# Four lists of operations for the graph layer of an eight-core attention and graph kernel

## The edit

In the graph layer the loops over steps give way to one written list of operations per engine. In these lists the operations of a unit stand in another order, with more of the next units' work between those of a job.

- The maxima and exponentials signal per graph (per map) instead of per pair.
- The gates go to a tile of their own, `gated`, and no longer overwrite the exponentials.
- ScalarE's exponentials have no accumulator (except in the last half). GpSimd folds each half's 128 columns in three additions to 16, and VectorE reduces these to the row sums.
- ScalarE alone copies the transposed gates out, both banks in one instruction of 128x1024.
- The last unit's second half goes graph by graph, from maxima to store, with five idle products on TensorE ahead of its transposes.
- At the start the load of WV no longer comes with WO and comes ahead of the mask, ScalarE makes the high part of WQ, and the first operations are reordered.

```diff
         head_sq = per_stream("head_sq", [P, GB * GH])
+        gated_all = sb("gated_all", [P, 2, GB * 4 * N])
...
-        raw_q_loaded, raw_k_loaded = sem("raw_q_loaded"), sem("raw_k_loaded")
+        raw_q_loaded, raw_k_loaded, raw_v_loaded = sem("raw_q_loaded"), sem("raw_k_loaded"), sem("raw_v_loaded")
...
             load_x(0, 0)
             sp.dma_start(raw_w[:, WQ], attn_w[0, WQ].rearrange("(c p) o -> p c o", p=P)).then_inc(raw_q_loaded, 16)
             sp.dma_start(raw_w[:, WK], attn_w[0, WK].rearrange("(c p) o -> p c o", p=P)).then_inc(raw_k_loaded, 16)
+            sp.dma_start(raw_w[:, WV], attn_w[0, WV].rearrange("(c p) o -> p c o", p=P)).then_inc(raw_v_loaded, 16)
             load_mask(0, 0)
-            sp.dma_start(raw_w[:, WV:WO + 1], attn_w[0, WV:WO + 1].rearrange("m (c p) o -> p m c o", p=P)) \
-              .then_inc(raw_loaded, 16)
             load_x(0, 1)
             load_mask(0, 1)
+            sp.dma_start(raw_w[:, WO], attn_w[0, WO].rearrange("(c p) o -> p c o", p=P)).then_inc(raw_loaded, 16)
...
+            def row_fold(u, half):
+
+                job = 2 * u + half
+                pool.wait_ge(job_exp, GB * 4 * (job + 1))
+                if job > 1:
+                    pool.wait_ge(row_sum_ready, job - 1)
+                p = job_probs[half].rearrange("p b r j -> p (b r) j")
+                n = N // 2
+                pool.tensor_tensor(fold[:, half], p[:, :, 0:n], p[:, :, n:N], ALU.add).then_inc(fold_step, 1)
+                for step in range(1, 3):
+                    n //= 2
+                    pool.wait_ge(fold_step, 3 * job + step)
+                    pool.tensor_tensor(fold[:, half, :, 0:n], fold[:, half, :, 0:n], fold[:, half, :, n:2 * n], ALU.add) \
+                        .then_inc(fold_step, 1)
 
...
+                normalised(2)
+                output_sum(0)
+                squares(3)
+                row_fold(1, 1)
+                norm_rows(LAST, 1)
+                normalised(3)
+                row_fold(2, 0)
+                squares(4)
+                output_sum(1)
+                norm_rows(ATTN_ITS, 0)
+                row_fold(2, 1)
+                normalised(4)
...
-                            last = transpose_half(0, 2, b * 4 + r, job_probs[half][:, b, r], a)
+                            last = transpose_half(0, 2, b * 4 + r, gated[half][:, b, r], a)
                 last.then_inc(gates_psum, 1)
 
...
+            def transpose_last_gates(b):
+
+                bank = 2 - 2 * b
+                pe.wait_ge(job_gate, 8 * LAST_UNIT + 4 + 4 * (b + 1))
+                if b == 0:
+                    pe.wait_ge(gates_high_ready, 2 * LAST_UNIT + 1)
+                else:
+                    pe.wait_ge(g_q_ready, LAST_UNIT + 1)
+                    pe.wait_ge(g_k_ready, LAST_UNIT + 1)
+                for r in range(4):
+                    for a in range(2):
+                        last = transpose_half(0, bank, r, job_probs[1][:, b, r], a)
+                last.then_inc(gates_psum, 1)
+
+            def last_values(b):
+
+                pe.wait_ge(gates_low_ready, 1 + b)
+                pe.wait_ge(gates_high_ready, 2 * LAST_UNIT + 2 + b)
+                for half in range(DC):
+                    for r in range(4):
+                        v = (4 * half + r) * DK
+                        last = pe.matmul(WORK[r * DK:(r + 1) * DK, 2 + b, half * N:(half + 1) * N],
+                                         map_value[LAST_UNIT % 3][:, b, 1, v:v + DK],
+                                         gates_t[1][half][:, b * 4 + r, :], start=True, stop=True)
+                last.then_inc(g_out_psum, 1)
+
...
+            def keep_busy(count):
+
+                idle_products(0, 0, count)
+
+            def keep_busy_first(count):
+
+                pe.wait_ge(g_q_ready, LAST_UNIT + 1)
+                idle_products(0, 0, count)
+
...
+            pe.wait_ge(const_ready, 1)
+            zero_products(1, WK1, 4)
+            pe.wait_ge(const_ready, 3)
+            transpose_x(0, 0)
             idle_products(1, WK1, 3)
-            transpose_x(0, 0)
-            idle_products(1, WK1, 2)
             credit(pe, scores_psum)
             idle_products(1, WK1, 2)
-            credit(pe, *pt_psum, o_psum, wo_psum)
+            credit(pe, *pt_psum, o_psum, wo_psum, q_psum, k_psum)
             idle_products(1, WK1, 1)
             project_q(0, 0, 0)
             project_k(0, 0, 0)
+            transpose_x(0, 1)
             project_v(0, 0, 0)
-            credit(pe, q_psum, k_psum)
-            transpose_x(0, 1)
             scores(0, 0)
             project_q(0, 1, 0)
...
+                transpose_n(3)
+                graph_project_q(4)
+                graph_project_k(4)
+                transpose_gates(2, 0)
+                job(3, 0)
+                graph_transpose_x(5)
+                transpose_gates(2, 1)
+                graph_map_value(5, 0)
+                gated_values(2)
+                job(3, 1)
+                transpose_out(2)
+                graph_map_value(5, 1)
+                transpose_n(4)
+                graph_project_q(5)
+                transpose_gates(3, 0)
+                job(4, 0)
...
+                transpose_last_gates(1)
+                last_values(0)
+                last_values(1)
+                transpose_last_out(0)
+                transpose_last_out(1)
+
+            graph_layer()
...
             def graph_exps(u, half, r):
 
                 h = 4 * half + r
-                act.wait_ge(job_max, 8 * u + h + 1)
+                done = GB * (8 * u + h)
                 for b in range(GB):
-                    last = act.activation(job_probs[half][:, b, r], job_probs[half][:, b, r], ACT.Exp, scale=-1.0,
-                                          bias=neg_max[half][:, b * 4 + r:b * 4 + r + 1],
-                                          accum_out=row_sum[u % 2][:, b, h:h + 1])
-                last.then_inc(job_exp, 1)
+                    if r == 0:
+                        act.wait_ge(job_max, done + b + 1)
+                    elif b == 0:
+                        act.wait_ge(job_max, done + GB)
+                    act.activation(job_probs[half][:, b, r], job_probs[half][:, b, r], ACT.Exp, scale=-1.0,
+                                   bias=neg_max[half][:, b * 4 + r:b * 4 + r + 1]).then_inc(job_exp, 1)
+
+            def gates_both(u, half):
+
+                act.wait_ge(gates_psum, 2 * u + half + 1)
+                act.activation(halves(flat_gates[u % 2][half]), WORK[:, 2:4, :].rearrange("p a (g i) -> p a g i", i=HP),
+                               ACT.Copy).then_inc(gates_high_ready, 1)
 
...
+            def last_exps(b, r):
+
+                act.wait_ge(job_max, GB * (8 * LAST_UNIT + 4) + b * 4 + r + 1)
+                act.activation(job_probs[1][:, b, r], job_probs[1][:, b, r], ACT.Exp, scale=-1.0,
+                               bias=neg_max[1][:, b * 4 + r:b * 4 + r + 1],
+                               accum_out=row_sum[1][:, b, 4 + r:5 + r]).then_inc(job_exp, 1)
+
+            def last_gates_high(b):
+
+                act.wait_ge(gates_psum, 2 * LAST_UNIT + 2 + b)
+                act.activation(halves(flat_gates[1][1])[:, 1, b * 4:(b + 1) * 4],
+                               WORK[:, 3 - 2 * b, 0:GB * P].rearrange("p (g i) -> p g i", i=HP), ACT.Copy) \
+                   .then_inc(gates_high_ready, 1)
+
...
+            split_halves_hi(0, 0)
+            act.wait_ge(raw_q_loaded, 16)
+            act.activation(w_part[HI][:, WQ], raw_w[:, WQ], ACT.Copy).then_inc(w_hi_ready, 1)
+            q_out(0, 0)
+            k_out(0, 0)
+            split_halves_hi(0, 1)
+            exps(0, 0, 0)
+            exps(0, 0, 1)
+            v_out(0, 0)
+            k_out(0, 1)
             attention(None, 0, 1)
...
+                graph_exps(2, 1, 3)
+                graph_q(4)
+                graph_k(4)
+                gates_both(2, 0)
+                graph_xt_hi(5)
+                graph_exps(3, 0, 0)
+                gates_both(2, 1)
+                graph_exps(3, 0, 1)
+                graph_exps(3, 0, 2)
+                graph_exps(3, 0, 3)
+                inverse_norms(4)
+                out_copy(2)
+                graph_exps(3, 1, 0)
+                graph_exps(3, 1, 1)
+                graph_exps(3, 1, 2)
+                graph_n(4)
+                graph_exps(3, 1, 3)
+                graph_q(5)
...
                     dve.wait_ge(job_psum, 2 * u + half + 1)
                     if u > 0:
                         dve.wait_ge(gates_psum, 2 * (u - 1) + half + 1)
+                        dve.wait_ge(fold_step, 3 * (2 * (u - 1) + half) + 1)
                     else:
                         dve.wait_ge(pt_psum[1][half], LAST + FULL)
                 for b in range(GB):
-                    last = dve.tensor_tensor_reduce(job_probs[half][:, b, r], SCORE[:, r, b * N:(b + 1) * N],
-                                                    graph_mask[:, t, s, b], 1.0, FAR, ALU.add, ALU.min,
```

(244 more changed lines are left out.)

531 lines of the change are left out of this document (390 added, 141 removed).

## The computation

```python
m = embs @ map_w.T + map_b
sem = heads(m)
n = sem / maximum(norm(sem), 1e-8)
cos_adj = (einsum('bhsd,bhtd->bhst', n, n) * ~sm) > 0.1
q, k = heads(m @ q_w.T + q_b), heads(m @ k_w.T + k_b)
p_attn = softmax(where(sm, -1e10, q @ k.T / sqrt(32))) * keep
adj = cos_adj * p_attn
sem_h = heads(embs @ gcn_map_w.T + gcn_map_b)
out = relu((adj @ sem_h) @ gcn_W.T / (adj.sum(-1) + 1.0))
x = layernorm(x + out)
```

## The kernel as it stood

| what | value |
|---|---|
| time, median of 3 runs | 383.7 us (382.59 to 383.78) |
| profiled execution: time, span of the slowest core | 384.0 us, 382.2 us |
| spans of the 8 cores | 379.3 to 382.2 us |
| TensorE (PE) busy | 332.0 us, 87% |
| VectorE (DVE) busy | 273.3 us, 72% |
| ScalarE (ACT) busy | 253.4 us, 66% |
| GpSimd (POOL) busy | 143.9 us, 38% |
| a GpSimd product of 128x512 (line 380, square) | 1042 ns |
| chain of work that ended last | PE 75%, ACT 10%, DVE 9% |

### Its profile

The page is one execution under the profiler, slowest core; times in us unless marked ns, Lnnn a source line. Parts: engine busy times, 40 slices in busy tenths (PEclk is TensorE's granted clock), DMA queues, the critical chain, the costliest instruction groups (busy, mean ns, idle before and its releaser), DMA issues.

```text
span 382.2 us, 11341 instructions; the slowest of 8 cores (379.3 to 382.2 us)
## 1 busy us (share of the span) xinstructions
PE 332.0 (87%) x4028; PEld 301.5 (79%) x4028; DVE 273.3 (72%) x1312; ACT 253.4 (66%) x941; POOL 143.9 (38%) x211
## 2 busy tenths in 40 slices
PE   7799999999999999999999987778879779775551
PEld 6699999999999999999999966566767667664440
DVE  3567888776788876766776673288879888885654
ACT  1486776777787777776767762288668776784441
POOL 1244665444466564423352433013223152251111
PEclk9999999999999999999999998899989899995565
DMA  7910000040000005000000000000000000000001
GB/s 183 256 47 2 2 1 3 2 126 2 3 2 3 2 3 169 2 0 3 3 2 2 3 2 2 2 0 3 3 2 30 2 31 2 30 29 14 17 27 55
DMA packets 11959, 10.17 MB, mean 27 GB/s; under 512 B 2944, under 2 KB 11904, under 8 KB 11904
## 3 DMA queue, kind: packets, MB, share of 16 engines
q1 hardware_dynamic: 11904, 9.46, 8.5%
HBM read 7.36 MB, written 2.10 MB: 25 GB/s over the span
## 4 chain that ended last, share of the span: by engine, by line
PE 75%; ACT 10%; DVE 9%; issue 2%; DMA 2%; SPq 0%; DVEq 0%; ACTq 0%
PE psum L439 44%; PE psum L471 7%; ACT probs_all L976 7%; PE psum L538 6%; PE psum L694 6%; PE psum L515 6%; PE psum L725 3%; DMA raw_w<-in_attn_w 2%; DVE probs_all L1253 2%; DVE bn L1122 2%; DVE scaled L1283 1%; PE psum L735 1%; DVE probs_all L1242 1%; PE psum L555 1%; DVE mean_var L1127 1%
## 5 line engine op out<-in xcount | busy, mean ns | idle before, releaser
L976 ACT ACTIVATE probs_all<-probs_all,neg_max 128x128 f32<-128x128 f32 x128 | 50.0, 395 | 38.4 <-DVE neg_max L1242 38.4
L862 ACT ACTIVATE probs_all<-probs_all,neg_max 128x128 f32<-128x128 f32 x192 | 74.1, 389 | 1.6 <-DVE neg_max L1082 1.6
L323 POOL TENSOR_TENSOR probs_all<-probs_all,rcp 128x512 f32<-128x512 f32 x24 | 25.0, 1042 | 91.2 <-DVE rcp L1092 91.2
L344 POOL TENSOR_SCALAR x_rows<-y_sum,neg_mean,rstd 128x256 f32<-128x256 f32 x62 | 39.1, 639 | 36.1 <-ACT rstd L888 35.4
L1082 DVE CUSTOM_DVE_ANT_0 probs_all<-psum,attn_mask 128x128 f32<-128x128 f32 x192 | 42.3, 286 | 0.0
L1242 DVE CUSTOM_DVE_ANT_0 probs_all<-psum,graph_mask 128x128 f32<-128x128 f32 x128 | 29.4, 286 | 13.1 <-PE psum L694 13.1
L862 ACT ACTIVATION_READ_ACCUMULATOR probs_all<-probs_all,neg_max 128x1 f32 x192 | 36.2, 188 | 0.0
L879 ACT ACTIVATE ot_hi<-psum 128x512 fp32r<-128x512 f32 x24 | 14.3, 597 | 32.2 <-PE psum L538 32.2
L471 PE MATMUL psum<-ident,probs_all 64*128 64x64 f32 x640 | 29.9, 238 | 4.9 <-ACT probs_t_all L984 3.9
L332 POOL TENSOR_TENSOR x_keep<-x_rows,bias_rows 128x512 f32<-128x512 f32 x24 | 31.3, 1302 | 4.8 <-DMA bias_rows<-in_attn_bo 3.2
L1101 DVE COPY probs_t_all<-psum 128x512 f32<-128x512 f32 x24 | 16.6, 691 | 23.0 <-PE psum L471 23.0
(11 more groups left out here) (120 smaller groups left out, 1013.5 us busy)
## 6 DMA issues: line engine op xcount, KB each, us to landing
x_rows<-in_x SPq DMA_DIRECT2D x8, 256.0 KB, 5.4
raw_w<-in_attn_w SPq DMA_DIRECT2D x2, 1024.0 KB, 8.0
out<-x_rows SPq DMA_DIRECT2D x8, 256.0 KB, 2.1
raw_w<-in_gcn_w SPq DMA_DIRECT2D x1, 1024.0 KB, 7.1
raw_w<-in_attn_w SPq DMA_DIRECT2D x2, 256.0 KB, 4.3
raw_w<-in_attn_w SPq DMA_DIRECT2D x1, 512.0 KB, 8.0
bias_rows<-in_attn_bo SPq DMA_DIRECT2D x3, 128.0 KB, 4.0
mask_words<-in_adj SPq DMA_DIRECT2D x8, 32.0 KB, 5.5
```

The source lines that it names most:

```text
L344: last = pool.tensor_scalar(x_rows[:, it % NT, s, b], y_sum[s][:, b * D:(b + 1) * D], neg_mean[s][:, b:b + 1], rstd[s][:, b:b + 1], ALU.ad ...
L862: last = act.activation(probs[s][:, b, h, :], probs[s][:, b, h, :], ACT.Exp, scale=-1.0, bias=neg_max[s][:, b * H + h:b * H + h + 1], accu ...
L976: last = act.activation(job_probs[half][:, b, r], job_probs[half][:, b, r], ACT.Exp, scale=-1.0, bias=neg_max[half][:, b * 4 + r:b * 4 + r ...
```

## Forecast, written ahead of the run

The prediction took VectorE to set the pace, busy 13.1 us of a 14.9 us step. Savings of 12 us in seven steps, 5 in the tail, 2 at the entry and 1 at the start made 20: 383.7 to 364 us, range 353 to 377.

## On the chip

The edit saved 8.0% of the run time.

The changed kernel takes 0.920 of the time before (95% interval 0.917 to 0.923), about 353 us instead of 383.7. The profiled execution took 352.5 us, with a span of 350.8 us on the slowest core (348.4 to 350.8 us over the eight) against 382.2 us. Busy times on that core: TensorE 325.7 us (93%), VectorE 266.9 (76%), ScalarE 250.0 (71%), GpSimd 179.0 (51%).

What follows compares the result with a forecast made beforehand.

Steps and rivals of the forecast that it cites:

- The pace of the full steps: Seven steps of the graph layer: each unit takes about 13.2 us instead of 14.9, 1.7 us less, 12 us in all.
- The entry into the graph layer: The 25.0 us entry into the graph layer, with TensorE busy 18.7: should give about 2 us.
- The tail: Last 31.0 us, from 351.2 us on: the last unit's serial chain overlaps once split by graph, giving 5 us.
- The start: The start of the kernel: should give about 1 us.
- The way to slower: Graph layer: GpSimd's folds delay normalised rows or slow VectorE; units gain 0.5 us, tail's gain lost, 388 us; slower: chance 0.08.

## Review

### Why the direction was right and the size too small

The prediction said 364 us, 20 us less, with a range down to 353; measured were about 353, some 31 less, at the edge of that range.

**The main cause: the order of the operations.** With the new order alone, and the old division of labour, the median core took 359.1 us instead of 380.0; with the new division of labour alone 373.2; with both 349.2. So some 21 of 31 us belong to the order, 7 to the division of labour in the old order, and 10 to it in the new one, where VectorE hardly waits any more. The order here is the whole of the new lists, with signals per graph and the last unit split by graph; the signals were not measured apart. Its gain lies mostly outside the full steps: about 9 us at the entry into the graph layer, about 8 from the last unit's first job to the end, and only 4.9 in the seven steps between (medians of the cores, which do not add up exactly). In these steps the division of labour alone gave more, 7.0 us, and both together 13.2.

**The pace of the full steps.** The prediction's sum gave 12 us for the seven steps, and 13.0 were measured, but the reason was only half right and the nearness is in part luck. It took VectorE for the engine that sets the pace, counted 0.9 us per unit of work off VectorE and 0.8 of waits saved by the new order, for which it gave no working; it saw 1.4 us per unit of accumulator reads leave ScalarE, and put nothing of that into the step. In the kernel before, VectorE did not set the pace alone: with the new division of labour alone its work fell from 13.1 to 12.1 us per step, but the time from a unit's first job to its second stayed at 9.3 us (9.2 before), because the chain there runs through the other units' work; only the way from the second job to the next unit's first fell, from 5.7 us to 4.9.

Of the division of labour it was the reads that counted. With the accumulators alone put back into the changed kernel, it became 8 us slower while VectorE had no more to do. The exponentials, with their reads, then make up 27 us of the chain of waits of the seven steps; without the reads they make up 8, and VectorE's extrema and gates take their place. Exponentials in a row start 0.39 us apart with the read and 0.29 without; for eight in each of fifteen halves that is an estimate of 11 us, of which 7.6 showed in the half steps (104.3 and 96.7 us), so the reads do not count in full in every half. The copies taken off VectorE were worth about 2 us.

**The entry into the graph layer.** The prediction put 2 us on it, from a busy share of 18.7 in 25.0 us; 8.7 were measured on the cores profiled. This was the term most in error. It had not asked what stood ahead of the first job: in the kernel before, TensorE transposed the second unit's input, waited for it to be split and made both its map and value products, part of them at half clock, before the first unit's job could start. The last operand of that job was ready at 240.8 us and the job started at 246.9; in the changed kernel it was ready at 237.7 and the job started at 238.3. With the old order of the entry put back the first job started 7.4 us later, and the end came 7.0 us later (medians of the cores).

**The tail.** 5 us were forecast from the last unit's first job to the end, from splitting the last unit by graph, and 9.7 measured. The split gave about 4: with the last unit whole, 19.0 us passed from the last job to the end instead of 15.4. The other 5.3 lie between the last unit's two jobs (10.7 us before, 5.4 after). The output rows of the unit before had stood there ahead of the last gates; with them put behind these gates in the kernel before, the stretch still took 8.9 us. TensorE's clock there was 0.50 before and 0.98 after. What each is worth was not measured.

**The start.** 1 us was forecast and 0.3 measured: the attention layers' last projections of q, k and v end at 218.0 us instead of 218.3 (medians).

**The way to slower** was that GpSimd's list would hold up the next job or slow VectorE. GpSimd is busy in 7.6 to 9.9 us of the steps from the third unit's on, where about 9 were forecast. From the first job to the end the others waited for it less than 2 us in all: 1.1 us for normalised rows, 0.5 us for the last folds. VectorE was slowed where its operations on two SBUF tensors fell on one of GpSimd's: by 3.4 us in all in the graph layer, 0.86 of it in one product ahead of the first job and the rest in 128x16 additions and products (one took 0.92 us instead of 0.18 behind a fold); in the kernel before the like cost 2.4 us. So this rival's mechanism was there, and its net price was about 1 us of VectorE's time. With the new division of labour alone the kernel was 6 us faster, not slower.

**The clock** was in no term of the sum. In the kernel before, of two like steps one took 14.9 us with the granted clock at 1.00 and another 15.9 with it at 0.89; in the changed kernel the full steps show 1.00, and in the two steps shown TensorE is busy 90% of the time instead of 81%. Part of the gain is therefore likely the clock's. This share was not measured by itself.

**Still open:** which links of the order carry its gain in the full steps. As a whole the new lists even out the two halves of a step: with them alone, from a unit's first job to its second 7.2 us pass instead of 9.2, and from there to the next unit's first 6.6 instead of 5.7. The most visible link, the gates of a first job waiting behind the output rows of the unit before, was not enough: turned round alone in the kernel before, it made it 4% slower, because the work put off came to stand ahead of the next job's extrema, and ScalarE's own list still held the last exponentials back.

### What to carry to other kernels

In a pipeline of several in-order engines, price an order by the chain from one use of the scarce buffer to the next: here 9.2 us of the 14.9 us step went by between two jobs, with other units' work in the chain, and the busy shares did not tell. Work taken off an engine pays only where it lies in that chain. Change the lists of all engines together: here a single swap in two of them cost 4%. And look at small things that stand in the chain in rows: an accumulator read costs 0.09 us, but 120 of them were worth 8 us of 357, though ScalarE was busy in only 11.3 us of a step of some 13.5.

### What the runs showed of the hardware

GpSimd's 128x512 additions of two tensors take 1.28 us (the folds) and 1.29 us (a residual, in the kernel before too), its square of the same size 1.04 us, which the prediction had taken for the folds. Its product of that size with one factor per row and head takes 1.04 us as well (in the attention layers); whether addition or a second full tensor makes the difference was not measured. And a VectorE product of two SBUF tensors took 1.55 us instead of 0.69, once in 24, when it started just after GpSimd's square (timeline of the changed kernel):

```profile
228.99 1.04 POOL L392 TENSOR_TENSOR square<-map_value 128x512 f32<-128x512 f32 x1 [0.81 <-DVE map_value L1546]
229.03 1.55 DVE L1423 TENSOR_TENSOR probs_all<-probs_all,rcp 128x512 f32<-128x512 f32 x1
```

The Trainium skill (SBUF — State Buffer, section "SBUF: two separate sides") says that VectorE and GpSimd share a pair of ports under an exclusive lock, that a VectorE operation with two SBUF inputs needs it against a GpSimd operation that reads SBUF, and that the later one blocks. The trace agrees to within 0.14 us: the product ends 0.55 us after the square, where it takes 0.69 us alone, and a 128x16 addition that took 0.92 us instead of 0.18 ends 0.04 us after the fold that it fell on.
